# Four graph layers on eight cores: the static order of every engine's work is planned anew

### What is the reference?

```python
# x: (16, 512, 128) f32, adj: (512, 512) f32
x = _layernorm(x + _L0_gnn_ref(x, adj, adj, ..., 5))      # gated GNN, five steps
x = _layernorm(x + _L1_gnn_ref(x, adj, adj, Theta1, bias))# Chebyshev hops, relu
x = _layernorm(x + _L2_gnn_ref(x, adj, q, k, v))          # masked attention
x = _layernorm(x + _L3_gnn_ref(x, adj, Ws, bias))         # scaled Laplacian, K = 3

# one of the five steps of layer 0
def step(h, _):
    m = jnp.einsum('nm,bmd->bnd', in_matrix, h)           # in_matrix is out_matrix here
    av = jnp.concatenate([m, m], axis=-1)
    u3 = h @ u3_w.T + u3_b
    z = jax.nn.sigmoid(av @ w3_w.T + w3_b + u3)
    r = jax.nn.sigmoid(av @ w4_w.T + w4_b + u3)
    hv = jnp.tanh(av @ w5_w.T + w5_b + (r * h @ u5_w.T + u5_b))
    return ((1.0 - z) * h + z * hv, None)
# layer 3
Tx1 = L @ x;  Tx2 = 2 * L @ Tx1 - x
out = x @ Ws[0] + Tx1 @ Ws[1] + Tx2 @ Ws[2] + bias
```

### What does the change do?

The lengths that the planner was given are changed (a pass of TensorE, a turn of two transposes, and the closing steps of the last stage), and all numbers of `PLAN` and `SHARED_PLAN` are replaced by those of a new plan. The operations, their waits and their tiles stay. Only the lines of the sort order that lie at either end are shown; every other row of both tables has new numbers in the same way.

```diff
-PASS, TURN = 120, 165
+PASS, TURN = 117, 218
...
-    "BN": [("norm stats", "dve", 420, "norm_steps", "bank1"),
-           ("norm moments", "dve", 150, "norm_steps", "norm_steps"),
-           ("norm std", "act", 70, "norm_steps", "norm_steps"),
+    "BN": [("norm stats", "dve", 390, "norm_steps", "bank1"),
+           ("norm moments", "dve", 210, "norm_steps", "norm_steps"),
+           ("norm std", "act", 180, "norm_steps", "norm_steps"),
            ("norm recip", "dve", 70, "rstd", "norm_steps"),
-           ("norm normed", "dve", 540, "normed", "rstd")],
+           ("norm normed", "dve", 640, "normed", "rstd")],
...
 # PLAN, four units per stage; stage 1 is the first mix, 31 is B, 32 is BN
-"A in1": {1: (8890, 9610, 9370, 9130),}
+"A in1": {1: (9592, 8890, 9124, 9358),}
-"A last": {1: (12490, 11770, 12610, 15680), ...
+"A last": {1: (11815, 12751, 11932, 17276), ...
-"B lo1": {31: (125149, 129637, 127753, 125869),}
+"B lo1": {31: (125095, 125563, 127411, 129259),}
-"norm stats": {..., 32: (125585, 130073, 128279, 126305),}
+"norm stats": {..., 32: (125525, 125993, 128227, 129689),}
-"norm moments": {..., 32: (126132, 130620, 128826, 126852),}
+"norm moments": {..., 32: (126720, 126510, 128744, 130206),}
-"norm recip": {32: (126725, 131120, 129326, 127542),}
+"norm recip": {32: (127390, 128617, 130079, 131056),}
-"norm normed": {..., 32: (127002, 131317, 129523, 127739),}
+"norm normed": {..., 32: (127587, 128954, 130416, 131253),}
```

More of the change, by code:

```diff
@@ L218 @@
 PLAN = {
[71 rows of a table removed]
-    "norm moments": {20: (70743, 74332, 81613, 80754), 24: (89122, 88775, 95476, 98067), 28: (105875, 109901,
-    113772, 115201), 32: (126132, 130620, 128826, 126852),}, "norm n_hi": {20: (72943, 76412, 83818, 82626), 28:
-    (107747, 112299, 116272, 117380),}, "norm n_lo": {20: (73420, 76889, 84295, 84995), 28: (110074, 112776, 117202,
-    117902),}, "norm normed": {20: (72303, 75772, 83178, 81986), 24: (91474, 90007, 96708, 99951), 28: (107107,
-    111659, 115548, 116740), 32: (127002, 131317, 129523, 127739),}, "norm recip": {32: (126725, 131120, 129326,
@@ L295 @@
-    127542),}, "norm rstd": {20: (71453, 75042, 82448, 81256), 24: (90744, 89277, 95978, 98808), 28: (106377,
-    110909, 114787, 116010),}, "norm stats": {20: (70231, 73612, 81101, 79978), 24: (88390, 88005, 94964, 97555),
-    28: (105363, 109389, 113260, 114689), 32: (125585, 130073, 128279, 126305),}, "norm std": {32: (126410, 130898,
-    129104, 127130),}, "norm summed": {20: (69769, 73150, 80419, 79516), 24: (87670, 87335, 94502, 96158), 28:
-    (104388, 108622, 112493, 113922),}, "norm var_eps": {20: (71228, 74817, 81890, 81031), 24: (90519, 89052, 95753,
@@ L300 @@
-    98583), 28: (106152, 110684, 114562, 115478),},
[71 rows of a table added]
+    "norm moments": {20: (71066, 73650, 80340, 80490), 24: (90743, 87891, 95099, 97690), 28: (105754, 107407,
+    112192, 116712), 32: (126720, 126510, 128744, 130206),}, "norm n_hi": {20: (73058, 75895, 82975, 84516), 28:
+    (108203, 110214, 114591, 118584),}, "norm n_lo": {20: (73535, 76372, 83452, 84993), 28: (108964, 111366, 115068,
+    119061),}, "norm normed": {20: (72418, 75165, 82335, 82847), 24: (91975, 89719, 96331, 99214), 28: (107557,
@@ new lines @@
+    109574, 113840, 117944), 32: (127587, 128954, 130416, 131253),}, "norm recip": {32: (127390, 128617, 130079,
+    131056),}, "norm rstd": {20: (71568, 74435, 80865, 81535), 24: (91245, 88601, 95601, 98484), 28: (106769,
+    108294, 112694, 117214),}, "norm stats": {20: (70346, 72930, 79828, 79443), 24: (90231, 87379, 94587, 97178),
+    28: (105204, 106671, 111680, 116200), 32: (125525, 125993, 128227, 129689),}, "norm std": {32: (127058, 126848,
+    129082, 130544),}, "norm summed": {20: (69884, 71748, 79108, 78773), 24: (88041, 86917, 94125, 95781), 28:
@@ L301 @@
+    (103964, 105904, 110913, 115433),}, "norm var_eps": {20: (71343, 74210, 80640, 80767), 24: (91020, 88376, 95376,
+    98259), 28: (106544, 108069, 112469, 116989),},
 }
 SHARED_PLAN = {
-    "adj hi": (21962, 22635, 25469, 30361), "adj lo": (22832, 24972, 27112, 31051), "adjT hi": (5200, 8100, 9200,
-    10200), "adjT lo": (5872, 8772, 10042, 10872), "biases": (13907,), "degree": (27872, 29142, 33873, 36022),
-    "diagonal": (24312, 26452, 30070, 32531), "dinv": (38776,), "dinv row": (38876,), "keep warm": (4630, 6962),
@@ L306 @@
-    "lap diagonal": (53552, 55898, 62703, 77589), "lap hi": (58606, 62491, 80519, 108054), "lap lo": (69223, 85695,
-    87085, 108744), "lap rows": (48876, 51126, 56538, 67673), "lap scaled": (56135, 61241, 68985, 100206),
[4 rows of a table removed]
+    "adj hi": (21800, 25828, 26501, 29760), "adj lo": (22490, 26518, 28658, 30778), "adjT hi": (5200, 8100, 9200,
+    10200), "adjT lo": (5872, 8772, 10042, 10872), "biases": (13816,), "degree": (26903, 30224, 34301, 36241),
+    "diagonal": (24610, 27998, 32198, 32918), "dinv": (41262,), "dinv row": (41362,), "keep warm": (4736, 6956),
@@ L312 @@
+    "lap diagonal": (52972, 55862, 58812, 65062), "lap hi": (56099, 61825, 71787, 84823), "lap lo": (59452, 63732,
+    85693, 110036), "lap rows": (51362, 53612, 57202, 61482), "lap scaled": (53844, 59049, 60017, 77182),
[4 rows of a table added]
 }
```

### What does the profiler show before the change?

One profiled execution on the slowest core, in us unless ns is written; L12 is line 12 of the kernel. 1 busy time (PEld: TensorE's weight loads), 2 busy tenths in 40 slices (PEclk: granted clock), 3 DMA queues, 4 the chain that ended last, 5 costly groups with the idle time before them and its releaser, 6 DMA issues.

```text
span 136.6 us, 3062 instructions; the slowest of 8 cores (135.0 to 136.6 us)
## 1 busy us (share of the span) xinstructions
PE 129.3 (95%) x1072; PEld 127.1 (93%) x1072; DVE 100.0 (73%) x337; ACT 91.9 (67%) x242; POOL 51.2 (38%) x69
## 2 busy tenths in 40 slices
PE   6969999999999999999999999999999999999950
PEld 6849999999999999999999999999999999999950
DVE  0349999598998679787999799076795989613682
ACT  3647799797787787889976674534599696645100
POOL 1000002978520458659395434842220253610000
PEclk9999999999999999999999999999999999999997
DMA  4999810000000340000000000000000000000022
GB/s 113 181 261 300 284 38 5 0 5 0 0 0 5 23 54 0 5 0 2 2 0 5 2 0 0 5 0 0 0 7 0 0 0 0 5 0 0 5 77 77
DMA packets 3423, 4.99 MB, mean 37 GB/s; under 512 B 592, under 2 KB 1744, under 8 KB 3408
## 3 DMA queue, kind: packets, MB, share of 16 engines
q1 hardware_dynamic: 3408, 4.79, 13.6%
HBM read 4.26 MB, written 0.53 MB: 35 GB/s over the span
## 4 chain that ended last, share of the span: by engine, by line
PE 86%; DMA 5%; DVE 4%; ACT 1%; SPq 1%; issue 1%; DVEq 0%; ACTq 0%
PE bank L570 10%; PE bank L563 10%; PE bank L564 10%; PE bank L542 7%; PE bank L547 7%; PE bank L543 7%; PE bank L537 6%; DMA At_f<-adjT 5%; PE bank L626 5%; PE bank L742 5%; PE bank L662 3%; PE bank L663 3%; DVE x_nat L1039 2%; PE bank L730 2%; PE bank L731 1%; PE bank L732 1%
## 5 line engine op out<-in xcount | busy, mean ns | idle before, releaser
L1125 POOL TENSOR_TENSOR t_lo<-hT,t_hi 128x256 fp32r<-128x256 f32 x16 | 11.8, 743 | 34.9 <-ACT t_hi L794 34.9
L1129 POOL TENSOR_TENSOR rstd<-rstd,neg_half 128x2 f32<-128x2 f32 x12 | 8.5, 707 | 21.6 <-DVE rstd L1033 21.5
L563 PE MATMUL bank<-adjT_hi,n_hi 128*128 128x256 f32 x64 | 16.4, 282 | 0.0
L564 PE MATMUL bank<-adjT_lo,n_hi 128*128 128x256 f32 x64 | 16.3, 280 | 0.0
L960 DVE TENSOR_TENSOR n_lo<-bank,n_hi 128x256 fp32r<-128x256 f32 x24 | 9.9, 418 | 7.0 <-ACT n_hi L794 6.8
L794 ACT ACTIVATE n_hi<-bank 128x256 fp32r<-128x256 f32 x24 | 9.2, 383 | 5.0 <-PE bank L663 2.8
L570 PE MATMUL bank<-adjT_hi,n_lo 128*128 128x256 f32 x64 | 12.2, 282 | 0.0
L563 PEld LDWEIGHTS bank<-adjT_hi,n_hi 128*128 128x128 f32 x64 | 12.1, 189 | 0.0
L564 PEld LDWEIGHTS bank<-adjT_lo,n_hi 128*128 128x128 f32 x64 | 12.1, 189 | 0.0
L542 PE MATMUL bank<-m_hi,w_hi 128*128 128x256 f32 x40 | 12.0, 303 | 0.0
L960 DVE TENSOR_TENSOR q_lo<-bank,q_hi 128x256 fp32r<-128x256 f32 x24 | 10.1, 420 | 1.9 <-ACT q_hi L794 1.3
(11 more groups left out here) (168 smaller groups left out, 478.3 us busy)
## 6 DMA issues: line engine op xcount, KB each, us to landing
At_f<-adjT SPq DMA_DIRECT2D x4, 256.0 KB, 7.5
A_f<-adj SPq DMA_DIRECT2D x1, 1024.0 KB, 11.4
late_raw<-late_w SPq DMA_DIRECT2D x1, 576.0 KB, 12.2
x_in<-x SPq DMA_DIRECT2D x2, 256.0 KB, 4.4
out<-x_nat SPq DMA_DIRECT2D x4, 128.0 KB, 1.7
w_raw<-w_w SPq DMA_DIRECT2D x1, 256.0 KB, 7.8
dinv_row<-dinv_scratch SPq DMA_DIRECT2D x1, 256.0 KB, 5.1
u_raw<-u_w SPq DMA_DIRECT2D x1, 128.0 KB, 7.6
```

The costliest lines, as they stand in the source:

```text
L563: pe.matmul(b1, n_hi[k][:, c, :], mat_hi[:, c, own], start=start and c == 0, stop=False)
L564: pe.matmul(b1, n_hi[k][:, c, :], mat_lo[:, c, own], start=False, stop=False)
L1125: pool.tensor_tensor(t_lo[k][:, own], hT[u][:], t_hi[k][:, own].bitcast(F32), ALU.subtract)\
```

### How long did it take before?

| | |
|---|---|
| median of 3 runs | 137.46 us (137.45 to 138.01) |
| the profiled execution | 138.3 us, span 136.6 us on its slowest core |
| spans of the eight cores | 135.0 to 136.6 us |
| TensorE busy | 129.3 us, 95%, 1072 matmuls |
| VectorE, ScalarE, GpSimd busy | 100.0, 91.9, 51.2 us |
| chain that ended last, shares | PE 86%, DMA 5%, DVE 4% |
| mean granted TensorE clock | 0.991 to 1.000 |

### What did the forecast say?

TensorE was taken to bound the kernel; 0.4 us gained from gaps in its work and 0.15 us in the tail gave a forecast of 136.9 us, range 136.2 to 137.9.

### What happened to the run time?

About level: a run takes 0.33% more time than it did.

The new order is slower by a third of a per cent. Over 22 runs each, the kernel after took 138.12 us and the kernel before 137.85 us (medians); the ratio, taken without the runs of either kernel that took over 1.5% longer than its fastest one, is 1.0033, with a 95% interval from 1.0016 to 1.0049. That interval lies above 1, so the kernel did not become faster, as was forecast, but slower by about 0.45 us.

The account below looks back on a forecast made before the run.

Parts of the forecast that it names:

- Only gaps can shrink, at most 1.8 us are left to win, and a plan with the measured lengths wins about half of what it promises: TensorE's work after 10.28 us: no instruction removed, 121.5 us against some 119.7 gapless; 0.4 us gained after waits and late operands.
- The new order packs dependent steps closer, TensorE meets some twenty operands late by 0.05 us more, and the time is 138.4 us: Strongest way to a slower kernel: real start 1.4 us later than planned, late operands in TensorE's in-order queue; over 0.5% slower: 0.18.
- TensorE's stretch is nearly gapless: TensorE from 10.28 us to the last pass's end at 131.78: 121.5 us, of which some 119.7 is gapless work.
- The tail gains 0.15 us: After TensorE's end: last unit's statistics go before the previous unit's normalisation, 2.5 us where 2.66 was measured.
- TensorE waits until 10.28 us: Early in the kernel: TensorE's one unavoidable wait, until the transposed adjacency's second quarter has landed and been rounded.

### Why was the prediction wrong?

**"Only gaps can shrink, at most 1.8 us are left to win, and a plan with the measured lengths wins about half of what it promises": this step failed.** The forecast took the new plan's own length for TensorE's work (120.6 us), granted half of the gain as lost, and expected 0.4 us. Measured over eight cores, TensorE's stretch from its first product with the second quarter of the adjacency to its last pass did not shrink from 121.22 us but grew to 122.03. The main cause is one wait of 0.6 us at 111 us. Two GpSimd instructions now ran back to back beside VectorE's two normalising passes of unit 1: the first pass was held to 0.75 us under a 0.73 us instruction, the second to 1.31 us under the last low part of the Laplacian (1.27 us), 1.98 us in all instead of 0.6, and TensorE stood at the turn that reads them. With the low part of the Laplacian moved to about 88 us and nothing else changed, the stretch was 121.41 us and the kernel took 137.21 us against 137.45 of before, no longer slower (ratio 0.9989, 0.9971 to 1.0006). With the instruction left in place and the two passes reading PSUM instead of SBUF, the pair took 0.73 us, the stretch was 121.37 us, and the kernel took 137.19 us against 137.36 (ratio 0.9997, 0.9977 to 1.0018). Nor was there a gain without the collision: where 120.6 us were planned and 0.4 us less than before were expected, the new order took 121.4 us against 121.2. A list of lengths, however well measured, has no entry for a pair of passes that is more than three times as long when another engine runs beside it, and the forecast looked for none.

**"The new order packs dependent steps closer, TensorE meets some twenty operands late by 0.05 us more, and the time is 138.4 us": near in time by luck, not in cause.** After has about seven more steps of over 0.15 us between TensorE's passes than before, on each core, but they leave no delay: near 108 us, with the same products behind them, the two orders are level (98.69 against 98.72 us since the arrival). Its condition, a start 1.4 us later than planned, was that of one core: in after the product planned for 8.89 us started at 8.97 us on the median core. Without the collision 0.2 us of longer stretch remain, all behind 108 us. No run shows their cause, and two traces of one order differ by nearly as much (0.14 us at the same product). A trial with before's order in the first two thirds was meant to place them; it made two new gaps of its own and took 138.55 us against 137.45.

**"TensorE's stretch is nearly gapless": right.** It is also why the change had no more than some tenths of a microsecond to win there and as much to lose at any one place.

**"The tail gains 0.15 us": right in kind, too small.** The gain is 0.43 us by the two traces (5.13 to 4.70 us from TensorE's last pass start to the end). The sum took each step of the last unit at its length in the old order, with moments at 0.34 and the normalisation of the unit before at 0.73; in the new order VectorE's instructions follow each other without a break and those two cost 0.17 and 0.61. With the new order of the last two stages alone, the tail fell by 0.35 us and the kernel took 137.00 us against 137.45, ratio 0.9969 (0.9953 to 0.9985).

**"TensorE waits until 10.28 us": true of the core that was read, not of the others.** The same product starts between 8.64 and 10.28 us on the eight cores of before. A forecast that hung the plan on one core's arrival took for fixed what changes from run to run.

The sum, then: 0.6 us for the collision and 0.2 for the unexplained remainder, less 0.4 in the tail, is 0.4 us slower; the timed runs gave a ratio of 1.0033, or 0.45 us. The time of 138.12 us lies 0.2 us above the range, which was also drawn from a median of before of 137.46 us in three runs, where all 22 gave 137.85. That part of the miss is in the starting value and not in the change.

### What carries over to other kernels?

When an order is planned from measured lengths, ask for each pair of engines whether an instruction's length depends on what the other does at the time: here VectorE passes from SBUF to SBUF beside GpSimd instructions of 0.73 and 1.27 us cost 0.6 us, more than the new tail won. Move long work that nobody waits for (the low part of the Laplacian had been free to run since 86 us) to a place where VectorE has no such pass, or let the pass read PSUM. And where one engine is 95% busy, read its starts step by step on all cores: busy time and the shares of the chain did not show a wait of 0.6 us, while a table by windows did (9.6 us busy of 10). Before blaming many small waits, compare the two orders at a point by which both have done the same products: here that cleared the first 108 us.

### What did the runs show of the hardware?

GpSimd's hold on VectorE goes instruction by instruction. On the eight cores of after, the first of the two passes began under GpSimd's 0.73 us one and took 0.75 us; the second took 1.30 to 1.31 us, under the 1.27 us one. Not every GpSimd instruction does it. Timeline of before, core 3:

```profile
82.64 0.60 DVE L1039 TENSOR_SCALAR x_nat<-x_nat,moments,rstd 128x128 f32<-128x128 f32 x2
...
82.77 0.78 POOL L1129 TENSOR_TENSOR rstd<-rstd,neg_half 128x2 f32<-128x2 f32 x1 [0.16 <-DVE rstd L1033]
```

The second pass of this pair began at 82.90, under GpSimd's power of 128x2 numbers, and took 0.34 us. It was not held for the whole of that instruction, as it would be by the rule of the Trainium skill's section named above ("SBUF — State Buffer", "Who interferes with whom"); the measurement decides. Free of GpSimd, the pass takes 0.34 us from SBUF and 0.40 us from PSUM.

In the profiled execution of after, core 0 was granted less than its full clock early on. The rows by window (us, busy time and count of PE, PEld, DVE, ACT and POOL, granted clock, DMA share, GB/s) of core 0:

```profile
7.00:11.00 4.00, 3.99 (x20) 3.87 (x21) 2.86 (x7) 3.07 (x10) 0.00 (x0) 0.57 0.89 283
...
11.00:15.00 4.00, 4.00 (x38) 4.00 (x37) 3.31 (x10) 2.73 (x9) 0.00 (x0) 1.00 0.98 300
```

Its mean grant was 0.57 between 7 and 11 us, the lower of the two levels (1.2 GHz) for most of that time, and passes started 0.21 us apart at 10.47 instead of 0.11 at 11.11. Just before, TensorE had stood for 1.82 us until the first quarter of the adjacency was there (7.01 us):

```profile
7.01 0.39 PE L556 MATMUL bank<-adjT_hi,n_hi 128*128 128x256 f32 x1 [1.82 <-ACT adjT_hi L754]
...
10.47 0.41 PE L556 MATMUL bank<-adjT_hi,n_hi 128*128 128x256 f32 x1
...
10.68 0.36 PE L557 MATMUL bank<-adjT_hi,n_lo 128*128 128x256 f32 x1
...
11.11 0.28 PE L556 MATMUL bank<-adjT_hi,n_hi 128*128 128x256 f32 x1
...
11.22 0.28 PE L557 MATMUL bank<-adjT_hi,n_lo 128*128 128x256 f32 x1
```

The other seven cores of after were granted 1.00 in this window, and none of their waits for the adjacency was longer than 0.5 us. Core 5 of before stood for 1.15 us before 10.28 us and kept its clock. No run here tests whether the wait is what lowered core 0's clock. A core like core 0 of after sets the time of the whole run: this execution took 139.5 us, where the median is 138.12.
